# One factor of a softmax ratio moved from VectorE to GpSimd, idle products moved, and another order for the last four tiles

### What does this kernel compute?

```python
energy = jnp.einsum('bqhad,bkhad->bahqk', qd, kd)        # 16 heads, two score maps (a = 0, 1)
energy = jnp.where(causal, NEG, energy)
scores = jax.nn.softmax(energy / np.sqrt(D), axis=-1)
diff = scores[:, 0] - lam * scores[:, 1]
diff = jax.nn.softmax(jnp.where(causal, NEG, diff), axis=-1)
att = jnp.einsum('bhqv,bvhd->bqhd', diff, v)
att = att * jax.lax.rsqrt(jnp.mean(att * att, axis=-1, keepdims=True) + EPS) * rms_w
x = x + (att * (1.0 - LAM_INIT)).reshape(b, s, E) @ Wo
x = x + 0.5 * ffn(layernorm(x))    # router logits, top tokens per expert, expert product
```

### What was edited?

The ratio `lam * esum0 / esum1` was one VectorE operation with two per-partition operands beside its input; now VectorE multiplies `rsum` by `lam` with one such operand, and GpSimd's scaling multiplies by `esum0` and by that. Idle products in slots 2 and 3 (four each) become eight and eight in slot 0. The lists of all four engines for the last four tiles are in another order; the router product of these tiles is a step of its own.

```diff
--- before.py
+++ after.py
@@ -1241,8 +1241,8 @@
                     rs_done.wait(dve, at.units(1))
                     h = at.first_head + j // 2
                     for i in range(2):
-                        ins = dve.tensor_scalar(gam[:, j, i:i + 1], esum[:, j, i, 0:1], rsum[:, j, i, 1:2],
-                                                lam[:, ds(h, 1)], ALU.mult, ALU.mult)
+                        ins = dve.tensor_scalar(gam[:, j, i:i + 1], rsum[:, j, i, 1:2], lam[:, ds(h, 1)], None,
+                                                ALU.mult)
                     ins.then_inc(gam_done.sem, 1)
 
                 def difference(i):
@@ -1484,33 +1484,33 @@
                     dve.tensor_copy(logits[:, u, :], c_bank(2, q)[:, 0:NX]).then_inc(lg_out.sem, 1)
 
                 def closing():
+                    normalise2(LAST - 1)
                     close_sums(0)
-                    normalise2(LAST - 1)
                     close_sums(1)
+                    close_norm(0)
+                    take_logits(LAST - 1)
                     close_sums(2)
+                    close_low(0)
+                    close_norm(1)
                     close_sums(3)
-                    close_norm(0)
-                    close_low(0)
-                    take_logits(LAST - 1)
-                    close_norm(1)
+                    close_norm(2)
                     close_low(1)
-                    close_norm(2)
+                    close_add(0)
+                    close_norm2(0)
                     close_low(2)
-                    close_add(0)
                     close_norm(3)
-                    close_low(3)
-                    close_norm2(0)
                     close_low2(0)
                     close_add(1)
+                    close_low(3)
                     close_norm2(1)
-                    close_low2(1)
                     close_add(2)
                     close_logits(0)
                     close_norm2(2)
+                    close_low2(1)
                     close_low2(2)
                     close_add(3)
+                    close_norm2(3)
                     close_logits(1)
-                    close_norm2(3)
                     close_low2(3)
                     close_logits(2)
                     close_logits(3)
@@ -1546,8 +1546,8 @@
                     def f(at):
                         j = at.j
                         lo, hi = span(j, i)
-                        gp.tensor_scalar(ex[j % 4][:, 1, lo:hi], ex[j % 4][:, 1, lo:hi], gam[:, j, i:i + 1], 1.0,
-                                         ALU.mult, ALU.mult).then_inc(scaled.sem, 1)
+                        gp.tensor_scalar(ex[j % 4][:, 1, lo:hi], ex[j % 4][:, 1, lo:hi], esum[:, j, i, 0:1],
+                                         gam[:, j, i:i + 1], ALU.mult, ALU.mult).then_inc(scaled.sem, 1)
                     return f
 
                 def shift(at):
@@ -1670,13 +1670,15 @@
 
                 def closing():
                     root2(LAST - 1)
+                    low2(LAST - 1)
                     close_root(0)
-                    low2(LAST - 1)
                     close_root(1)
                     close_root(2)
                     close_root(3)
-                    for q in range(CLOSE):
-                        close_root2(q)
+                    close_root2(0)
+                    close_root2(1)
+                    close_root2(2)
+                    close_root2(3)
 
                 run_bodies(gp,
                            [[(5, shift), (2, mask)],
@@ -1898,30 +1900,32 @@
                     ac.copy(c_y(q), c_bank(3, q)).then_inc(y_out.sem, 1)
 
                 def closing():
-                    for q in range(CLOSE):
-                        close_square(q)
+                    close_square(0)
                     high2(None, LAST - 1)
+                    close_square(1)
+                    close_square(2)
                     take_x2(LAST - 1)
                     close_high(0)
+                    close_square(3)
                     close_take(0)
-                    take_y(None, LAST - 1)
                     close_high(1)
                     close_high(2)
                     close_take(1)
+                    close_high2(0)
+                    take_y(None, LAST - 1)
+                    close_take(2)
                     close_high(3)
-                    close_high2(0)
-                    close_take(2)
+                    close_take2(0)
+                    close_take(3)
                     close_high2(1)
-                    close_take2(0)
                     close_high2(2)
-                    close_y(0)
-                    close_take(3)
                     close_take2(1)
                     close_high2(3)
+                    close_y(0)
+                    close_take2(2)
+                    close_take2(3)
                     close_y(1)
-                    close_take2(2)
                     close_y(2)
-                    close_take2(3)
                     close_y(3)
 
                 run_bodies(ac,
@@ -2159,6 +2163,9 @@
 
                 def close_heads(q):
                     al_done.wait(pe, LAST + q)
+                    if q == 0:
+                        prob_done.wait(pe, 2 * pair(NT - 1, STEPS - 1) + 1)
+                        att_out.wait(pe, (NT // TB) * H - 1)
                     if q >= 2:
                         at_out.wait(pe, LAST + q - 2)
                     close_turn(c_pair(0, q), c_split(q), ant_done)
@@ -2177,9 +2184,12 @@
                         y_out.wait(pe, LAST - 1)
                     close_turn(c_pair(2, q), c_split2(q), xt2_done)
 
+                def close_route(q):
+                    xt2_out.wait(pe, LAST + q)
+                    three(pe, c_bank(2, q)[:, 0:NX], *parts(c_xt2(q), wr_h, wr_l, 0, NX)).then_inc(route_done.sem, 1)
+
                 def close_expert(q):
                     xt2_out.wait(pe, LAST + q)
-                    three(pe, c_bank(2, q)[:, 0:NX], *parts(c_xt2(q), wr_h, wr_l, 0, NX)).then_inc(route_done.sem, 1)
                     if q >= 2:
                         y_out.wait(pe, LAST + q - 2)
                     pe.matmul(c_bank(3, q), ones_b[:, :], bias_b[:, :], start=True, stop=False)
@@ -2189,24 +2199,26 @@
                     turn_x2(LAST - 1)
                     route(LAST - 1)
                     expert(0)(LAST - 1)
-                    expert(1)(LAST - 1)
-                    prob_done.wait(pe, 2 * pair(NT - 1, STEPS - 1) + 1)
-                    att_out.wait(pe, (NT // TB) * H - 1)
                     close_heads(0)
                     close_o(0)
                     close_heads(1)
+                    expert(1)(LAST - 1)
                     close_o(1)
                     close_heads(2)
+                    close_turn2(0)
                     close_o(2)
-                    close_turn2(0)
-                    close_expert(0)
                     close_heads(3)
+                    close_route(0)
                     close_o(3)
                     close_turn2(1)
+                    close_expert(0)
+                    close_route(1)
+                    close_turn2(2)
                     close_expert(1)
-                    close_turn2(2)
+                    close_turn2(3)
+                    close_route(2)
                     close_expert(2)
-                    close_turn2(3)
+                    close_route(3)
                     close_expert(3)
 
                 run_bodies(pe,
@@ -2214,7 +2226,7 @@
                             [(0, energies(0)), (0, energies(1)), (8, weigh(0)), (8, weigh(1)),
                              (0, energies(2)), (7, turn_diff(1))],
                             []],
-                           {1: [prep(turn_x)], 2: [idle(4)], 3: [idle(4, False)], 4: [prep(project(0, 0))],
+                           {0: [idle(8, False), idle(8)], 1: [prep(turn_x)], 4: [prep(project(0, 0))],
                             5: [idle(4)], 6: [prep(project(0, 1))],
                             8: [idle(4), post(turn_heads), prep(project(1, 0))], 10: [prep(project(1, 1))],
                             11: [idle(4), post(product_o(0)), post(product_o(1))], 12: [prep(turn_chunks(0))],
```

### Where does the old version spend its time?

How to read it: one execution, slowest core, us unless ns; L and a number is a source line. 1 busy time by engine, 2 the same in 40 slices (tenths; PEclk the granted TensorE clock), 3 DMA queues, 4 the chain that set the end, 5 groups by cost and what they waited for, 6 DMA issues and landing times. The chain is left out here.

```text
span 1705.9 us, 46110 instructions
## 1 busy us (share of the span) xinstructions
PE 1417.1 (83%) x10944; PEld 978.9 (57%) x10944; DVE 1448.4 (85%) x5825; ACT 1251.0 (73%) x3426; POOL 1065.1 (62%) x1493
## 2 busy tenths in 40 slices
PE   3999465999999999999999999999999899996710
PEld 2644232666666666666666666666666666665300
DVE  5878636888899999999999999999999888884387
ACT  2355254888889898999999999899898877774320
POOL 4422263666677778878888787778887766555100
PEclk9999787899999999999999999999999999997955
DMA  8012524111112211212111122211121100001196
GB/s 328 1 45 69 184 48 81 32 29 36 33 47 55 51 49 49 58 51 54 48 48 48 54 52 55 54 49 50 49 60 42 50 19 18 18 18 37 50 358 242
DMA packets 166282, 116.00 MB, mean 68 GB/s; under 512 B 122577, under 2 KB 126801, under 8 KB 166226
## 3 DMA queue, kind: packets, MB, share of 16 engines
q1 hardware_dynamic: 166226, 115.33, 23.0%
HBM read 50.26 MB, written 33.55 MB: 49 GB/s over the span
## 5 line engine op out<-in xcount | busy, mean ns | idle before, releaser
L1706 ACT ACTIVATE ex<-bank,nbias 128x512 f32<-128x512 f32 (+3 forms) x1024 | 542.4, 547 | 35.2 <-DVE bank L1229 34.9
L1229 DVE TENSOR_SCALAR_CACHE_REDUCE bank<-bank,nesc 128x512 f32<-128x512 f32 (+3 forms) x1024 | 507.8, 553 | 58.6 <-PE bank L1975 57.4
L2004 PE MATMUL bank<-vs,pr 128*128 (+1 forms) x2560 | 336.2, 281 | 19.5 <-DVE att L1277 19.1
L2004 PEld LDWEIGHTS bank<-vs,pr 128*128 128x128 f32 x2560 | 318.0, 198 | 56.5 <-DVE att L1277 29.9
L1723 ACT ACTIVATE pr<-bank 128x128 f32<-128x128 f32 (+3 forms) x512 | 232.8, 455 | 121.1 <-PE bank L1987 120.2
L1549 POOL TENSOR_SCALAR ex<-ex,gam 128x128 f32<-128x128 f32 (+3 forms) x512 | 306.2, 609 | 0.0
L1973 PE MATMUL bank<-ks,hall 96*128 (+2 forms) x1024 | 269.8, 309 | 34.4 <-DMA hall<-hall 21.7
L1256 DVE CUSTOM_DVE_ANT_0 df<-ex 128x128 f32<-128x128 f32 (+3 forms) x512 | 265.9, 538 | 3.0 <-POOL ex L1549 1.8
L1987 PE MATMUL bank<-cst,df 128*128 128x128 f32 x1280 | 237.7, 285 | 33.5 <-ACT pr L1723 30.5
L1706 ACT ACTIVATION_READ_ACCUMULATOR ex<-bank,nbias 128x1 f32 x1024 | 233.0, 228 | 0.0
L1975 PE MATMUL bank<-mask_b,ident_b 128*128 128x128 bf16 x1024 | 210.0, 224 | 0.0
(11 more groups left out here) (360 smaller groups left out, 3009.7 us busy)
## 6 DMA issues: line engine op xcount, KB each, us to landing
hall<-turned SPq DMA_DIRECT2D x336, 64.0 KB, 2.1
x_dram<-hall SPq DMA_DIRECT2D x8, 1024.0 KB, 4.9
hall<-x_dram SPq DMA_DIRECT2D x8, 1024.0 KB, 14.3
c_y<-y_dram SPq DMA_DIRECT2D x8, 1024.0 KB, 14.3
out_dram<-hall SPq DMA_DIRECT2D x8, 1024.0 KB, 4.7
hall<-in_x SPq DMA_DIRECT2D x7, 1024.0 KB, 14.0
x<-x_dram SPq DMA_DIRECT2D x28, 256.0 KB, 2.7
x_dram<-x SPq DMA_DIRECT2D x28, 256.0 KB, 2.7
```

The source lines that it names most:

```text
L1229: dve.tensor_scalar(part, part, nesc[:, 0:1], None, ALU.mult, ALU.min, accum_out=nbias[:, j, i, a:a + 1]).then_inc(bias_done.sem, 1)
L1706: ac.activation(ex[j % 4][:, a, lo:hi], energy(j, i)[:, a, :], ACT.Exp, bias=nbias[:, j, i, a:a + 1], scale=-1.0, accum_out=esum[:, j, i, ...
L2004: mm = pe.matmul(bank[:, 7, t * DV:(t + 1) * DV], pr[j % 2][:, lo + k * P:lo + (k + 1) * P], val, start=(k == 0), stop=(k == t))
```

### How fast was the old version?

| | |
|---|---|
| device time, median of 3 runs | 1709.64 us (1707.56 to 1713.64) |
| the profiled execution: its time, its span | 1708.26 us, 1705.9 us |
| VectorE (DVE) busy over the span | 1448.4 us (85%) |
| TensorE (PE) busy | 1417.1 us (83%) |
| ScalarE (ACT) busy | 1251.0 us (73%) |
| GpSimd (POOL) busy | 1065.1 us (62%) |
| L1244, ratio, VectorE, x512 | 115.0 us busy, 266 ns each |
| L1549, scaling, GpSimd, x512 | 306.2 us busy, 609 ns each |
| mean granted clock of TensorE | 0.929 of full |

### Did it help?

The kernel needs nearly the same time, 0.34% less.

The changed kernel takes 1705.64 us (median of 20 runs, 1697.25 to 1715.46) where the kernel before takes 1710.06 us on the same chips (median of 20, 1706.56 to 1713.89). The ratio is 0.9966, with a 95% interval of 0.9954 to 0.9978: about 5.8 us faster by this ratio (the two medians lie 4.4 us apart), where about 20 had been forecast.

The account below looks back on a forecast made before the run. VectorE was taken as the bound from 400 to 1300 us, TensorE next. 1709.6 - 20 (ratio op) - 2 (order of last tiles) = about 1688, taken as 1690 for GpSimd's longer pass; 8 in 10 between 1673 and 1711 us.

Parts of the forecast that it names:

- VectorE sets the pace of the loop: From 400 to 1300 us VectorE is busy 859 of 900 us, TensorE 836, ScalarE 813, GpSimd 714.
- The ratio op gives 71 ns, 512 times, 36 us: VectorE's ratio op with one operand fewer: 266 to 195 ns, 36 us less work, 26 us of it inside the 900.
- 55 to 60% of it arrives, since TensorE is next: Of VectorE's 36 us about 20 us shorten the loop, as VectorE (833) is then level with TensorE (836).
- GpSimd takes up to 96 ns more per scaling, and has slack for it: GpSimd's scaling, 475 to 571 ns, up to 49 us in all; busy 714 to about 749 of 900, far from bound.
- The rival: GpSimd's extra 1.5 us per tile delays TensorE's low halves in all 32 tiles: +13 us, about 1722; slower by over 0.3%: 0.12.
- The order of the last four tiles, 2 us: Last four tiles, TensorE busy 10.7 of 20 us at half clock, bound by hand-overs: new order gains 2 us.
- The moved idle products, nothing: Idle products moved between slots change their number by little, so they were given no effect.

Follow-up runs that it names:

- VectorE's half alone: Kernel before with only the ratio op cut to one per-partition operand, GpSimd's scaling as before, first exponential sum's factor left out: 1708.4 us, ratio 0.9974.

### Why was the prediction right or wrong?

**The main cause of the measured outcome.** The kernel became 0.34% faster because of the new order of the last four tiles: that part alone gave a ratio of 0.9941, 10.1 us. The moved idle products took nearly all of it back, 1.0054 or 9.2 us slower alone. The split ratio, that is, the shorter ratio op on VectorE with the longer scaling on GpSimd, gave 0.9977, 3.9 us faster alone. The three sum to -0.28%, within the interval of the measured -0.34% (0.9954 to 0.9978). The change without the moved idple products was not run; from the two other ratios it would be near 0.992 (an estimate). The forecast had the direction, with the weights wrong: 20 us for the ratio, 2 for the order, none for the idle products, and its range of 1673 to 1711 held the time only near its upper end.

**VectorE sets the pace of the loop: right as far as it goes.** In the kernel before VectorE is busy 37.95 of the 39.40 us of a steady body (one turn of the loop with TensorE at full clock). In every variant that was traced its ops follow each other through it, and the longest idle time is 0.6 to 0.7 us, for GpSimd's power op (L1660, before the head norm). But part of that busy time is time in which VectorE is held by GpSimd, so the pace is set by the two together.

**The ratio op gives 71 ns, 512 times, 36 us: mis-sized.** It fell from 266 to 206 ns, so 60 ns and 31 us by duration. Of the 0.96 us per body (16 ops) only 0.49 us arrived between its start and the next op's; a further 0.12 us came back as waiting before or in a 128x1 variance op right behind. The duration of an op and the time from its start to the next start are not the same thing (266 and 236 ns here).

**55 to 60% of it arrives, since TensorE is next: the step that failed.** Nothing of it arrives in a steady body, and TensorE is not why: in the changed kernel VectorE waits for it 0.16 us in such a body. The body grew from 39.39 to 39.72 us, because the difference op (the subtraction of the two score maps, on VectorE), which reads two tiles of SBUF, is held while GpSimd works on the scaling of a later step: one of 0.42 us took 0.83 us and ended 0.27 us after the scaling. With the split alone, the ratio op gave 0.49 us per body and the difference ops took 0.76 us more. The two halves were separated: with the shorter ratio op alone and GpSimd as before, the body stayed at 39.40 us, since VectorE came to the scaling earlier and waited there (one difference op 0.84 us for 0.42); with the wider scaling alone it grew to 39.98 us, by 0.67 us more of difference ops. Beside that wider scaling the shorter ratio op does gain 0.26 of its 0.49 us (39.98 to 39.72), but that is less than the scaling costs. The prediction read waits from a list of waits, and this hold is not there: it is inside the op's own duration.

**GpSimd takes up to 96 ns more per scaling, and has slack for it: the size was right, the slack was not.** The scaling took 81 ns more on the mean (609 to 690), 73 to 78 ns at every width where no difference op ran beside it, and GpSimd was busy 753 us in the 900 where 749 had been forecast. But its idle share was no measure of the cost, as the cost falls on VectorE and by moment: alone, the longer scaling made the kernel 4.3 us slower.

**The rival, that GpSimd's longer pass delays the low halves (the remainders of values kept in two f16 parts) which TensorE transposes, +13 us: it did not happen.** TensorE's wait for GpSimd's low half (L1644) in 400 to 1300 us was 19.6 us before and 19.5 after.

**The order of the last four tiles, 2 us: mis-sized, five times too small.** The prediction read the stretch rightly, as bound by hand-overs, but put no figure of the rows on it. The last tiles went from 83.4 to 71.6 us with the order alone. The first output product came 4.9 us sooner, of which 3.7 because an older tile, which TensorE had to transpose first, no longer stood behind the four on the other engines (on GpSimd alone, behind a power op of 3.17 us); 6.9 us came behind that product.

**The moved idle products, nothing: wrong.** They were counted, not placed. With them moved alone, TensorE waited at slot 0 of the first body without a tile to prepare for ScalarE's copy of the last tile (2.46 us) and then did eight products ahead of the energies; VectorE waited 6.40 us and the body took 48.1 us for 40.6. In the early bodies they had a part in a gain, which the granted clock shows, first before, then in the changed kernel:

```profile
320.00:400.00 80.00, 72.60 (x533) 52.33 (x531) 71.27 (x310) 66.91 (x199) 51.28 (x84) 0.94 0.14 32
400.00:600.00 200.00, 184.72 (x1434) 134.26 (x1434) 185.27 (x797) 173.99 (x498) 149.77 (x217) 0.95 0.18 43
```

```profile
320.00:400.00 80.00, 73.26 (x580) 53.19 (x579) 74.84 (x333) 71.41 (x213) 58.35 (x89) 1.00 0.15 33
400.00:600.00 200.00, 184.10 (x1488) 132.63 (x1487) 189.46 (x822) 179.77 (x516) 164.46 (x226) 1.00 0.19 46
```

The stretches at 1.2 GHz between 320 and 480 us (27.3 us in all) are gone. In the early stage, the first six bodies, TensorE was at 1.2 GHz for 37.5 us before and 10.7 us with the whole change, 27.7 us with the idle products moved alone and 30.7 us with the split alone. The stage took 9.3 us less with the whole change, 0.9 us less with the idle products alone (the first body grew by 2.3 us) and 5.5 us less with the split alone. So each of the two takes away part of the half clock there, and together they take away most of it.

**What stays open.** With the split alone, each steady body is 0.33 us longer, and yet the median of ten runs is 4.3 us lower. Its ten executions had a mean granted clock of 0.928 to 0.935, the 21 of before beside them 0.923 to 0.929. So less time at half clock is the likely reason. It is not shown: both traces of the split alone are of executions near 1713 us (clock 0.928 and 0.929), and in them the steady stage is 8.0 us longer and the early one 5.5 us shorter. Where the executions near 1707 us gain was not traced; the same holds for the 4.4 us of VectorE's half alone. Why the wider scaling costs only 4.3 us as a whole, when its steady stage is 12.7 us longer, is open in the same way. Part of this is which execution was traced: that of before took 1708.26 us, while the 21 runs of before beside these kernels have their median at 1712.6, so a whole read against this trace comes out some 4 us too long.

### What carries over to other kernels?

Work moved from VectorE to GpSimd is not free where GpSimd has idle time: look at which VectorE ops read two SBUF tiles, lay them beside GpSimd's ops in the timeline of one loop body, and price the overlap. An op whose own duration changes between forms or places of the same shape (0.42 and 0.83 us) tells of a hold that no wait list names. Before a filler is moved, look at what it would wait for in its new place and at who stands behind it; and where a tail is bound by hand-overs, price the order of its steps before the arithmetic.

### What did the runs show of the hardware?

- A second per-partition operand costs VectorE about 60 ns on a 128x1 op (206 ns with one, 266 ns with two; 154 ns with constants only, L1418 before).
- On GpSimd a second per-partition operand costs 73 to 78 ns at every width from 128 to 512 columns (368 to 446 ns for 128x128, 688 to 765 ns for 128x512), where no difference op ran beside it. The means by form hide it: 490 to 668 ns for 128x256, 786 to 761 ns for 128x384.
- The hold works in both directions. In the kernel before, a 128x384 scaling that started while a 128x512 difference op ran took 1010 ns (43 times) and ended 0.45 us after it, and 583 ns with none beside it (45 times). By the Trainium skill, page "SBUF — State Buffer", section "SBUF: two separate sides", it is decided by who starts first; these traces agree, as in both directions the op that started second ended a fixed time after the first, 0.45 us here and 0.54 us for a 128x512 difference op behind a 128x256 scaling. The pairs were found in the traces; no run set them up.
- Less work made the loop slower: with GpSimd's scaling cut to one column the kernel took 1755.8 us beside 1711.9, with a steady body of 39.86 us at best and 44.7 us in bodies with 10.2 us of TensorE at 1.2 GHz.
- The changed kernel spreads more from run to run than before (18.2 us for 7.3 us over 20 runs each), and its time follows the mean granted clock: 0.934 to 0.938 in the seven runs under 1701 us, 0.925 and 0.926 in the two of 1715.5 us.
